# Sinkhorn plan, attention and mixture of experts: the transposed exponentials made by TensorE instead of loaded, with row sums and splits on VectorE

### What does this kernel compute?

```python
K = jnp.exp(-M / MU)                       # M is x, MU = 0.1
K = K / jnp.maximum(K.sum(axis=(-2, -1), keepdims=True), EPS)
def step(carry, _):
    u, u_prev, v = carry
    diff = jnp.sqrt(jnp.sum((u - u_prev) ** 2, axis=-1))
    active = jnp.max(diff) > TOL
    v_new = c_ / jnp.maximum(jnp.einsum('bnm,bnk->bmk', K, u), EPS)
    u_new = r_ / jnp.maximum(jnp.einsum('bnm,bmk->bnk', K, v_new), EPS)
    ...
(u, _, v), _ = jax.lax.scan(step, (u0, u_prev0, v0), None, length=ITERS + 1)   # 31 steps
P = u * K * jnp.swapaxes(v, -2, -1)
```

### What does the change do?

The transposed copy of x is no longer an input of the kernel. The second half of x is issued by ScalarE's queue instead of SyncE's, in the place of that load. ScalarE takes one exponential for each batch, without accumulation; TensorE transposes it into two PSUM banks (6 and 7), and VectorE sums the rows in two reductions of four batches each. The scaling of kr is divided: four batches on VectorE, four on ScalarE; ScalarE then scales the transposed tiles out of PSUM into kcT. VectorE makes all four splits. The memsets of `floor` and of the PSUM columns stand ahead of the sums, and VectorE's wait for the small inputs stands at the marginals' scaling.

```diff
@@ sync @@
-            for half in range(2):
-                bs = slice(HB * half, HB * half + HB)
-                sp.dma_start(x_sb[:, bs, :], x[bs].rearrange("b n m -> n b m")).then_inc(x_in[half], 16)
+            sp.dma_start(x_sb[:, 0:HB, :], x[0:HB].rearrange("b n m -> n b m")).then_inc(x_in[0], 16)
@@ gpsimd @@
-            pool.wait_ge(kcT_scaled, B)
-            g.tensor_tensor(kcT[:, 1], kcT[:, 0], upper(kcT[:, 0]), ALU.subtract).then_inc(kcT_split, 1)
@@ scalar @@
-            act.dma_start(xT_sb[:], xT.rearrange("b m n -> m b n")).then_inc(xt_in, 16)
+            act.dma_start(x_sb[:, HB:B, :], x[HB:B].rearrange("b n m -> n b m")).then_inc(x_in[1], 16)
 
             for b in range(B):
                 act.wait_ge(x_in[b // HB], 16)
-                nc.scalar.activation(kr[:, 0, b, :], x_sb[:, b, :], ACT.Exp, scale=-1.0 / MU,
-                                     accum_out=rowsum[:, b:b + 1]).then_inc(exp_done, 1)
+                nc.scalar.activation(kr[:, 0, b, :], x_sb[:, b, :], ACT.Exp, scale=-1.0 / MU).then_inc(exp_done, 1)
+
+            act.wait_ge(kT_mm, B)
+            act.wait_ge(cs_ready, 2)
+            for b in range(HB, B):
+                nc.scalar.activation(kr[:, 0, b, :], kr[:, 0, b, :], ACT.Copy, scale=rs[:, b:b + 1]).then_inc(kr_scaled, 1)
             for b in range(B):
-                act.wait_ge(xt_in, 16)
-                nc.scalar.activation(kcT[:, 0, b, :], xT_sb[:, b, :], ACT.Exp, scale=-1.0 / MU).then_inc(exp_done, 1)
-
-
-            act.wait_ge(cs_ready, 1)
-            for b in range(B):
-                act.wait_ge(exp_done, B + b + 1)
-                nc.scalar.activation(kcT[:, 0, b, :], kcT[:, 0, b, :], ACT.Copy, scale=cs[:, b:b + 1]
-                                     ).then_inc(kcT_scaled, 1)
+                nc.scalar.activation(kcT[:, 0, b, :], bank[6 + b // HB][:, P * (b % HB):P * (b % HB) + P], ACT.Copy,
+                                     scale=cs[:, b:b + 1]).then_inc(kcT_scaled, 1)
@@ tensor @@
             pe.wait_ge(const_made, 3)
-            pe.wait_ge(exp_done, B)
-            mm(bank[0][:, 0:B], ones[:], rowsum[:], start=True, stop=True).then_inc(total_mm, 1)
+            for b in range(B):
+                pe.wait_ge(exp_done, b + 1)
+                nc.tensor.transpose(bank[6 + b // HB][:, P * (b % HB):P * (b % HB) + P], kr[:, 0, b, :], ident[:]
+                                    ).then_inc(kT_mm, 1)
+            pe.wait_ge(rows_summed, 2)
+            mm(bank[1][:, 0:B], ones[:], rowsum[:], start=True, stop=True).then_inc(total_mm, 1)
@@ vector @@
-            dve.wait_ge(small_in, 16 * N_SMALL)
             v.memset(kept[:, 0, :], 0.0)
             v.memset(kept[:, 1, :], 1.0)
             v.memset(active[:], 1.0).then_inc(active_done, 1)
             v.memset(inv[:, 1, 0, :], 1.0)
             done(v.memset(inv[:, 1, 1:PARTS, :], 0.0))
-
-            dve.wait_ge(total_mm, 1)
-            done(v.tensor_scalar(total[:], bank[0][:, 0:B], EPS, None, ALU.max))
-            done(v.reciprocal(inv_total[:], total[:]))
-            v.tensor_tensor(cs[:], c_sb[:], inv_total[:], ALU.mult).then_inc(cs_ready, 1)
-            done(v.tensor_tensor(rs[:], r_sb[:], inv_total[:], ALU.mult))
-            for b in range(B):
-                last = v.tensor_scalar(kr[:, 0, b, :], kr[:, 0, b, :], rs[:, b:b + 1], None, ALU.mult)
-            done(last)
-            done(v.tensor_tensor(kr[:, 1], kr[:, 0], upper(kr[:, 0]), ALU.subtract))
-            v.tensor_tensor(kr[:, 2], kr[:, 1], upper(kr[:, 1]), ALU.subtract).then_inc(kernels_made, 1)
-
             done(v.memset(floor[:], LOWEST))
...
             dve.wait_ge(floor_made, 3)
 
+            for half in range(2):
+                bs = slice(HB * half, HB * half + HB)
+                dve.wait_ge(exp_done, HB * half + HB)
+                v.tensor_reduce(rowsum[:, bs], kr[:, 0, bs, :], AX.X, ALU.add).then_inc(rows_summed, 1)
+
+            dve.wait_ge(total_mm, 1)
+            done(v.tensor_scalar(total[:], bank[1][:, 0:B], EPS, None, ALU.max))
+            done(v.reciprocal(inv_total[:], total[:]))
+            dve.wait_ge(small_in, 16 * N_SMALL)
+            v.tensor_tensor(rs[:], r_sb[:], inv_total[:], ALU.mult).then_inc(cs_ready, 1)
+            v.tensor_tensor(cs[:], c_sb[:], inv_total[:], ALU.mult).then_inc(cs_ready, 1)
+            dve.wait_ge(cs_ready, 1)
+            dve.wait_ge(kT_mm, B)
+            for b in range(HB):
+                v.tensor_scalar(kr[:, 0, b, :], kr[:, 0, b, :], rs[:, b:b + 1], None, ALU.mult).then_inc(kr_scaled, 1)
+            dve.wait_ge(kr_scaled, B)
+            done(v.tensor_tensor(kr[:, 1], kr[:, 0], upper(kr[:, 0]), ALU.subtract))
+            v.tensor_tensor(kr[:, 2], kr[:, 1], upper(kr[:, 1]), ALU.subtract).then_inc(kernels_made, 1)
+            v.memset(kept[:, 0, :], 0.0).then_inc(iz_ready, PARTS)
+
+            dve.wait_ge(kcT_scaled, B)
+            done(v.tensor_tensor(kcT[:, 1], kcT[:, 0], upper(kcT[:, 0]), ALU.subtract))
+            v.tensor_tensor(kcT[:, 2], kcT[:, 1], upper(kcT[:, 1]), ALU.subtract).then_inc(kernels_made, 1)
             dve.wait_ge(dn_mm, 1)
             v.tensor_scalar(dnorm[:], bank[5][:, 0:B], DN_EPS, None, ALU.add).then_inc(norm_in, 1)
-            v.memset(kept[:, 0, :], 0.0).then_inc(iz_ready, PARTS)
-            dve.wait_ge(kcT_split, 1)
-            v.tensor_tensor(kcT[:, 2], kcT[:, 1], upper(kcT[:, 1]), ALU.subtract).then_inc(kernels_made, 1)
```

More of the change, by code:

```diff
@@ L43, with adaln_attn_ffn @@
 DN_EPS = 1e-8
-def adaln_attn_ffn(nc, x, xT, r, c, wqT, wkT, wvT, woT, bias_cols, bo, modT, router, gate_up, down,
+def adaln_attn_ffn(nc, x, r, c, wqT, wkT, wvT, woT, bias_cols, bo, modT, router, gate_up, down,
                    zero_row, slot_rows, out):
@@ L56, in adaln_attn_ffn @@
         x_sb = sb("x_sb", [P, B, P])
-        xT_sb = sb("xT_sb", [P, B, P])
         r_sb = sb("r_sb", [P, B])
@@ L172, in adaln_attn_ffn @@
         bank = [ctx.enter_context(nc.psum_tensor(f"bank{i}", [P, 512], F32)) for i in range(8)]
-        xt_in = sem("xt_in")
         x_in = [sem(f"x_in_{half}") for half in range(2)]
@@ L186, in adaln_attn_ffn @@
         kcT_scaled = sem("kcT_scaled")
-        kcT_split = sem("kcT_split")
+        kT_mm = sem("kT_mm")
+        rows_summed = sem("rows_summed")
+        kr_scaled = sem("kr_scaled")
         kernels_made = sem("kernels_made")
@@ L1264 @@
         "x": a["x"],
-        "xT": a["x"].transpose(0, 2, 1),
         "r": a["fside_BxS_0"].T,
```

### What did one profiled run look like?

One profiled execution on the slowest core, in us unless ns is written; L12 is line 12 of the kernel. 1 busy time (PEld: TensorE's weight loads), 2 busy tenths in 40 slices (PEclk: granted clock), 3 DMA queues, 4 the chain that ended last, 5 costly groups with the idle time before them and its releaser, 6 DMA issues.

```text
span 230.9 us, 7279 instructions
## 1 busy us (share of the span) xinstructions
PE 167.3 (72%) x2343; PEld 132.0 (57%) x2343; DVE 154.7 (67%) x544; ACT 103.7 (45%) x288; POOL 135.3 (59%) x292
## 2 busy tenths in 40 slices
PE   0215666666666666658989999999999799999920
PEld 0114555555555555547556667667667677888720
DVE  0496666666666766674798999999887474655400
ACT  4851000001100000004989999999975520565610
POOL 7253333333333333358948889999994640388883
PEclk9999999999999999999999999999999679999995
DMA  6992279999992000000000000000000105644442
GB/s 179 243 411 77 35 35 30 110 189 183 169 169 25 0 0 0 0 0 3 1 3 0 3 0 0 3 1 3 1 3 12 58 23 136 132 35 42 38 37 24
DMA packets 20639, 13.93 MB, mean 60 GB/s; under 512 B 1552, under 2 KB 20240, under 8 KB 20368
## 3 DMA queue, kind: packets, MB, share of 16 engines
q1 hardware_dynamic: 17168, 11.71, 29.3%
q0 software_dynamic: 2416, 1.52, 5.7%
q10 hardware_dynamic: 1040, 0.52, 0.8%
HBM read 6.98 MB, written 7.75 MB: 64 GB/s over the span
## 4 chain that ended last, share of the span: by engine, by line
PE 45%; issue 27%; POOL 16%; POOLq 4%; DVE 2%; DMA 2%; ACT 2%; SPq 1%; DVEq 0%; ACTq 0%
PE bank L729 11%; PE bank L740 5%; PE bank L834 4%; PE bank L966 3%; POOL u_now L415 3%; PE bank L943 3%; POOL u_diff L419 3%; PE bank L947 3%; POOL u_diff L417 3%; POOL u_prev L424 3%; PE bank L755 2%; DMA modT_sb<-modT_dram 2%; PE bank L920 2%; PE bank L705 2%; POOLq L413 2%
## 5 line engine op out<-in xcount | busy, mean ns | idle before, releaser
L690 PE MATMUL bank<-inv,kr 128*128 128x1 bf16 (+1 forms) x744 | 24.9, 166 | 22.6 <-DVE inv L1023 16.7
L488 POOL TENSOR_TENSOR probsT<-probsT 128x512 f16<-128x512 f32 x32 | 37.1, 1160 | 6.4 <-ACT probsT L310 6.2
L558 ACT ACTIVATE moved_each<-bank 128x8 f32<-128x8 f32 x31 | 5.5, 178 | 76.3 <-PE bank L699 76.3
L690 PEld LDWEIGHTS bank<-inv,kr 128*128 128x128 bf16 x744 | 22.3, 104 | 25.2 <-DVE inv L1023 19.2
L310 ACT ACTIVATE probsT<-bank 128x512 f16<-128x512 f32 x64 | 34.9, 611 | 0.0
L729 PE MATMUL bank<-kT_head,qT_group 128*128 128x512 f32 x64 | 33.6, 610 | 0.7 <-DVE shifted L1069 0.7
L525 POOL DMA_INDIRECT out_dram<-block_out,block_rows x15 | 23.5, 1567 | 14.8 <-ACT block_out L665 11.7
L415 POOL TENSOR_TENSOR u_now<-r_sb,inv 128x8 f32<-128x8 f32 x31 | 7.2, 231 | 41.4 <-DVE inv L1023 39.6
L740 PEld LDWEIGHTS bank<-ident,probs 128*128 128x128 f32 x128 | 15.8, 141 | 16.5 <-issue 10.7
L690 PE MATMUL bank<-inv,kcT 128*128 128x1 bf16 (+1 forms) x744 | 24.3, 166 | 0.0
L1018 DVE TENSOR_TENSOR_SCAN sums<-bank,floor 128x32 f32<-128x32 f32 x62 | 13.9, 224 | 15.2 <-PE bank L690 15.2
(11 more groups left out here) (186 smaller groups left out, 351.2 us busy)
## 6 DMA issues: line engine op xcount, KB each, us to landing
slot_rows_dram<-block_rows SPq DMA_DIRECT2D x8, 520.0 KB, 13.6
gu_sb<-gate_up_dram SPq DMA_DIRECT2D x1, 2304.0 KB, 10.0
down_sb<-down_dram SPq DMA_DIRECT2D x1, 1152.0 KB, 12.3
block_rows<-slot_rows_dram SPq DMA_DIRECT2D x15, 65.0 KB, 2.0
out_dram<-zero_row_dram SPq DMA_DIRECT2D x1, 960.0 KB, 37.9
x_sb<-x_dram SPq DMA_DIRECT2D x2, 256.0 KB, 4.5
xT_sb<-xT_dram ACTq DMA_DIRECT2D x1, 512.0 KB, 4.9
out_dram<-y_sb SPq DMA_DIRECT2D x2, 256.0 KB, 2.7
```

The costliest lines, as they stand in the source:

```text
L488: g.tensor_tensor(probsT16[:, t % RING, 1], probsT[:, t % RING], probsT16[:, t % RING, 0], ALU.subtract).then_inc(split_done, 1)
L690: last = mm(out[:, COLS * b:COLS * b + PARTS - k], upper(matrix[:, k, b, :]), upper(inv[:, side, 0:PARTS - k, b:b + 1]).rearrange("p k b - ...
```

### How fast was the old version?

| what | value |
|---|---|
| median of 3 runs | 231.82 us (231.58 to 232.78) |
| the profiled execution's own time | 232.66 us |
| its span, first to last instruction | 230.9 us |
| granted TensorE clock, mean of the span | 0.972 of full speed |
| busy: PE, DVE, ACT, POOL | 167.3, 154.7, 103.7, 135.3 us |
| first product of the loop | 16.15 us |

### What happened to the run time?

The edit saved 1.2% of the run time.

The kernel after takes 229.37 us (median of 6 runs, 228.44 to 230.33), the kernel before 232.22 us (median of 6 runs, 230.78 to 232.78). The ratio is 0.9884, with a 95% interval of 0.984 to 0.9928: 1.2% faster, or 2.7 us of 232.2. Runs of either kernel scatter over some 2 us. Lowest against lowest the gain is 2.34 us, highest against highest 2.45.

What follows compares the result with a forecast made beforehand. One dependent chain ahead of the unchanged 31-step loop was taken to set the gain: its steps sum to about 17.4 us at the marker against 19.30, so 231.8 - 1.9 gives 229.9, said as 230.0; range 228.8 to 231.2 us.

Steps and rivals of the forecast that it cites:

- the shift of the loop's rhythm: Marker, second scan of step 0: at 19.30 us before, forecast about 17.4, 1.9 us earlier, with the loop itself unchanged.
- the transposed load: Start of the chain: without its 512 KB and without accumulators, last exponential at about 6.2 us instead of 7.97.
- The split's move: Without GpSimd, kr's two splits take 2.45 us; VectorE also owns both splits of kcT, 2.45 more.
- the other reading: Rival on kr's second split: 2.80 us is its own price, both second splits cost 1.6 more, 233.1 us; no separate chance.
- Last exponential: End of the exponentials of x on ScalarE: forecast at about 6.2 us instead of 7.97.
- Totals' matmul: Start of the totals' matmul, behind VectorE's row reduction: forecast 7.0 us instead of 8.21.
- Scaling: Start of kr's scaling: 1.5 us after the totals' matmul as before, so 8.5 us.
- kr's splits: Splits of kr on VectorE: from 9.75 us, after shared scaling of 1.25 instead of 1.66, to 12.2.
- kcT's end: End of both splits of kcT on VectorE: 2.45 us behind kr's splits, so 14.7 us.
- The row sums' move: VectorE row reduction behind the last exponential: adds about 0.7 us, an estimate.
- The tail behind the splits: Norms' add, square root, 1.28 us table load and probe: about 1.9 us to 16.6; flag and update 0.7 more.
- later stages would return a little: Behind the marker: a little of the gain may be lost, so 230.0 us was said instead of 229.9.

### Why was the prediction right, and where its steps missed?

The prediction was that only the shift of the loop's rhythm counts, 1.9 us, and that the time would be 230.0 us. The kernel took 229.37 us against 232.22, ratio 0.9884 (0.984 to 0.9928). The rhythm moved by 2.43 us (the second scan of the loop's step 0 from 19.30 to 16.87 us), the last flag of the loop by 2.44, so nothing was given back inside it. The time lies in the forecast range and the mechanism held, but the shift was forecast 0.5 us too small.

**The main cause is the transposed load.** With its 512 KB put back, unread, and x's second half behind the first again, the time was 230.82 us instead of 229.37 and the scan came at 18.30 instead of 16.87. With the same two loads of x in one queue and the transposed one left out, the scan was at 16.11 (one run). So the bytes cost 2.19 us: the chain starts with the exponentials of x, and beside the bytes the second half of x landed 5.5 us after its issue instead of 3.3. The change itself lost 0.76 of that again by putting the second half in ScalarE's queue; load and queue together are worth 1.43 of the 2.43 us.

**The split's move was right in mechanism and in its small worth.** A split is the subtraction of a matrix's upper halves. The prediction read the 2.80 us of VectorE's second split of kr as the work of GpSimd's split of kcT beside it, and dismissed the other reading, an own price of 2.80 that would have made the kernel slower at 233.1 us. In the kernel before, with kcT's first split on VectorE as the only edit, the same split took 1.22 us. Yet the scan gained only 0.57 us there, since VectorE then makes the fourth split itself, and the time did not move (ratio 1.0003, 0.9976 to 1.003). Given back to GpSimd in the kernel after, it cost 0.68 us at the scan and left VectorE idle for 1.77 us. The Trainium skill, "SBUF — State Buffer", section "SBUF: two separate sides", says that an operation of VectorE with two inputs in SBUF and one of GpSimd that reads SBUF exclude each other: the first to start has the shared port pair for its whole length, and the other is fully blocked. The traces agree. VectorE's running split kept its 1.23 us, GpSimd's split ended 1.75 us after it (1.74 in the kernel before), and GpSimd's multiplication of 8 columns, 0.20 us elsewhere, took 1.10 us beside a split.

**The sum by its steps.** Last exponential: forecast about 6.2, measured 6.33 us. Totals' matmul: 7.0, measured 7.11. Scaling: 8.5, measured 8.38. kr's splits: from 9.75, measured 9.83; their end 12.2, measured 12.32. kcT's end: 14.7, measured 14.72. These times held within 0.15 us, from kr's splits on partly by luck: from the totals' matmul to the scaling it was 1.27 us, not 1.5, and the shared scaling took 1.45 us, not 1.25, so two errors of 0.2 us cancelled. The row sums' move, which the prediction charged with 0.7 us behind the last exponential, was nearly neutral, since ScalarE's accumulator rows cost almost as much: with the sums back on ScalarE the scan came 0.13 us later.

**The steps that missed.** The tail behind the splits was mis-sized. Forecast: 1.9 us for the norms' add, ScalarE's square root, table load and probe, then 0.7 for ScalarE's flag and VectorE's update, so about 17.4 (the steps add up to 17.3). Measured: 1.74 us from the end of the splits at 14.72 to the flag at 16.46, which starts before the probe's end, and 0.41 from the flag to the scan. In step 0 of the kernel before it is 0.70 from the flag to the scan at 19.30, but there the scan waits for the products behind the flag; in the kernel after they were done. The flag's line in the kernel before:

```profile
18.60 0.18 ACT L558 ACTIVATE moved_each<-bank 128x8 f32<-128x8 f32 x1 [0.77 <-PE bank L699]
```

These terms and the rounding make the 0.5 us between 17.4 and 16.87. That ScalarE's table load holds this step was right: with the norms' add moved ahead of the splits the scan followed the products at 16.60. The second miss was the guess that later stages would return a little; they did not return any of it up to the last flag. The further 2.3 us by which the profiled spans differ (4.7 against 2.43) are no gain of the change. About 1.4 of them are the late clock: 0.50 of full from 182 to 184 us before and 1.00 for the same work after, where another kernel that has the change showed the same fall to 0.50. Some 0.3 lie between the loop and the attention and 0.5 behind the last write's issue; their cause stays open.

**The ledger at the scan.** Of 2.43 us, the load and the queue of x's second half are 1.43 (2.19 less 0.76) and the split's engine 0.68, together 2.11. The remaining 0.32 is a balance of several parts. The norms' add, which the change moved behind kcT's last split, costs 0.27 us at the scan against a place ahead of all splits; the row sums' move gains 0.13. The shared scaling and the memsets moved ahead were not run by themselves. In the kernel before, the memsets and the add stand between the end of kr's splits at 15.46 and the start of kcT's at 16.01, a gap that the kernel after does not have.

### What carries over to other kernels?

When a kernel starts with a load that everything waits for, count the bytes in flight beside it, whatever queue they are in: 512 KB that nobody needed yet cost 2.19 us of 232. Two halves that are used one after the other did better here in one queue, in that order, than in two; that is one run. Where an operation is over twice as long as its twin (2.80 against 1.22 us), look at what the neighbouring engine runs beside it. Moving that neighbour's work onto the busy engine earned little: 1.58 us saved on one split, 1.22 spent on another.

### What was not expected of the hardware?

Two queues were worse than one for two halves of the same tile. With 256 KB in each of two queues the first half landed 3.8 us after its issue and the second 4.2. One behind the other in one queue they took 3.0 and 3.3, although the second was issued 0.5 us later, and the first exponential started at 3.83 instead of 4.62 us. That is one run of the one-queue form, against four of the two-queue form whose first exponentials started at 4.54 to 4.73. The Trainium skill, "DMA: Bandwidth & Descriptors", section "Issuing engines are not separate DMA queues", says that transfers of all issuing engines interleave on the same 16 DMA engines; its section "Queues, rings and completion order" has each of them take turns between queues. That the first half shares with the second, instead of preceding it, fits the 0.8 us by which it landed later, but no run here shows the turns themselves.
